# Six layer norms read moments that the writers of x leave behind, the last attention's bias is added by group, and two routines are rearranged

### Which function is being tuned?

```python
def _layernorm(x, axis=-1, eps=1e-05):
    m = jnp.mean(x, axis=axis, keepdims=True)
    v = jnp.var(x, axis=axis, keepdims=True)
    return (x - m) / jnp.sqrt(v + eps)
...
x = x + jnp.tanh(g_xattn[0]) * _L0_xattn_ref(_layernorm(x), ctx_1024, ...)   # x0: softmax heads, mask
x = x + jnp.tanh(g_ffn[0]) * _L0_ffn_ref(_layernorm(x), ...)                 # f0: 8 attention experts
x = x + jnp.tanh(g_xattn[1]) * _L1_xattn_ref(_layernorm(x), ctx_1024, ...)   # x1
x = x + jnp.tanh(g_ffn[1]) * _L1_ffn_ref(_layernorm(x), ...)                 # f1: 32 routed experts
x = x + jnp.tanh(g_xattn[2]) * _L2_xattn_ref(_layernorm(x), ctx_1024, ...)   # x2: sigmoid heads
x = x + jnp.tanh(g_ffn[2]) * _L2_ffn_ref(_layernorm(x), ...)                 # f2: 8 routed experts
x = x + jnp.tanh(g_xattn[3]) * _L3_xattn_ref(_layernorm(x), ctx_1024, ...)   # x3: mixed features, bias b_qv
x = x + jnp.tanh(g_ffn[3]) * _L3_ffn_ref(_layernorm(x), ...)                 # f3: small MLP per feature
```

### What was edited?

`load_inputs`, `head_attention` with one expert (x0, x2), `context_attention` with mix (x3) and `gather_outputs` (f1, f2) take each sequence's moments right after x is written. The six layer norms that follow these (all but those ahead of x1 and f1) call `normalise_transpose`, which finishes all moments at once, applies three sequences of four on VectorE and one on ScalarE through four buffers, and transposes as before. In x3, GpSimd adds the bias to each group at its start. For the sigmoid attention x2, the output projection stands ahead of the weighing in TensorE's slot. `invert_places` builds one f32 table by token number in place of two bf16 tables by row and by sequence, with eight buffers, and the other table is made by GpSimd and VectorE in turn.

```diff
@@ load_inputs
+                sp.sem_inc(s_moments, 2 * GB)
                 with sp.Fori(0, steps // 2) as it:
                     for par in range(2):
                         g = it * 2 + par
                         sp.wait_ge(s_tr, g + 1)
+                        sp.wait_ge(s_moments, g * GB + GB)
...
+            @block.vector
+            def _(dve):
+                with dve.Fori(0, steps // 2) as it:
+                    for par in range(2):
+                        g = it * 2 + par
+                        dve.wait_ge(s_x[par], it * 16 + 16)
+                        for j in range(GB):
+                            dve.bn_stats(core.stats[:, g * GB + j, :], x[:, g * GB + j, :]).then_inc(s_moments, 1)
...
+def normalise_transpose(nc, core, name, rows=None):
+    x, stats, mean, rstd = core.x, core.stats, core.mean, core.rstd
+    GB, KEEP, OWN = 4, 4, 3
...
+            @block.vector
+            def _(dve):
...
+                step(dve.tensor_tensor(t[1], me, mo, ALU.subtract))
+                step(dve.tensor_tensor(t[2], stats[:, :, 2], stats[:, :, 5], ALU.add))
+                step(dve.tensor_tensor(t[0], me, mo, ALU.add))
...
+                with dve.Fori(0, turns) as turn:
+                    for k in range(KEEP):
+                        g = turn * KEEP + k
+                        dve.wait_ge(s_tr, g + 1)
+                        if rows is not None:
+                            dve.wait_ge(s_row[k], turn * 16 + 16)
+                        for j in range(OWN):
+                            b = g * GB + j
+                            ins = dve.tensor_scalar(xn[k][:, j, :], x[:, b, :], mean[:, bass.ds(b, 1)],
+                                                    rstd[:, bass.ds(b, 1)], ALU.subtract, ALU.mult)
+                        ins.then_inc(s_xn_dve, 1)
+            @block.tensor
+            def _(pe):
...
+                        pe.wait_ge(s_xn_dve, g + 1)
+                        pe.wait_ge(s_xn_act, g + 1)
+                        pe.wait_ge(s_out, g + 1)
+                        for j in range(GB):
+                            mm = pe.transpose(pT[k % 2][:, j * S:(j + 1) * S], xn[k][:, j, :], core.ident[:, :])
+                        mm.then_inc(s_tr, 1)
+            @block.scalar
+            def _(act):
+                def apply(g, k, turn):
+                    act.wait_ge(s_tr, g + 1)
...
+                    for j in range(OWN, GB):
+                        b = g * GB + j
+                        ins = act.activation(xn[k][:, j, :], x[:, b, :], ACT.Identity, bias=shift[:, bass.ds(b, 1)],
+                                             scale=rstd[:, bass.ds(b, 1)])
+                    ins.then_inc(s_xn_act, 1)
+                def take(g, k):
+                    act.wait_ge(s_tr, g + KEEP + 1)
+                    act.activation(core.xnT[:, bass.ds(g * (GB * S), GB * S)], pT[k % 2][:, :], ACT.Copy).then_inc(s_out, 1)
...
@@ head_attention, TensorE's slot
+                    if live[8] and not softmax:
+                        project_out(u - 8, i, s.j % 4, None)
                     if live[4]:
                         weigh(u - 4, s.pr - 2, s.buf(4), i, (s.j - 4) % 4)
...
-                    if live[8]:
+                    if live[8] and softmax:
...
-                        project_out(u - 8, i, s.j % 4, u if live[1] and softmax else None)
+                        project_out(u - 8, i, s.j % 4, u if live[1] else None)
@@ head_attention, VectorE's update
                     dve.scalar_tensor_tensor(xb, ps_out, by, xb, ALU.mult, ALU.add).then_inc(s_upd, 1)
+                    if not staged:
+                        dve.wait_ge(s_upd, cnt(s_upd, u + 1))
+                        dve.bn_stats(core.stats[:, k, :], xb).then_inc(s_moments, 1)
@@ context_attention
+                    if live(0):
+                        xb = core.x[:, bass.ds(i * GB, GB), :] if not isinstance(i, int) else core.x[:, i * GB:i * GB + GB, :]
+                        pool.tensor_tensor(xb, xb, bias[:, :].unsqueeze(1).to_broadcast([P, GB, D]), ALU.add
+                                           ).then_inc(s_bias, 1)
...
                         if mix is None:
                             dve.wait_ge(s_pn.sem, s_pn.after(i - 2))
+                        else:
+                            dve.wait_ge(s_bias, i - 2)
...
                         ins.then_inc(s_upd.sem, 1)
+                        if mix is not None:
+                            dve.wait_ge(s_upd.sem, s_upd.after(i - 2))
+                            for b in range(GB):
+                                bb = i * GB + (b - 3 * GB)
+                                dve.bn_stats(core.stats[:, bb, :], core.x[:, bb, :]).then_inc(s_moments, 1)
...
                 if mix is not None:
-                    dve.tensor_scalar(bias[:, :], bias[:, :], coef, None, ALU.mult).then_inc(s_upd.sem, 1)
-                    dve.wait_ge(s_upd.sem, s_upd.after(steps + 1))
-                    dve.tensor_tensor(core.x[:, :, :], core.x[:, :, :],
-                                      bias[:, :].unsqueeze(1).to_broadcast([P, B, D]), ALU.add).then_inc(s_upd.sem, 1)
@@ invert_places
-    KEEP = 4
+    KEEP = 8
...
-                for n in range(N):
-                    b, k = n // 2, n % 2
+                for b in range(B):
+                    n = 2 * b
...
-                    pool.tensor_scalar(at[n % KEEP][:, :], col[:, :], high[k][:, b:b + 1], None, ALU.is_equal
-                                       ).then_inc(s_high, 1)
+                    pool.tensor_scalar(at[n % KEEP][:, :], col[:, :], high[0][:, b:b + 1], None, ALU.is_equal
+                                       ).then_inc(s_even, 1)
...
-                    dve.tensor_scalar(by_row[n % KEEP][:, :], col[:, 0:P], low[k][:, b:b + 1], own[:, 0:1], ALU.is_equal,
-                                      ALU.mult).then_inc(s_low, 1)
-                    dve.tensor_scalar(by_seq[n % KEEP][:, :], col[:, 0:P], low[k][:, b:b + 1], float(b), ALU.is_equal,
+                    if k == 1:
+                        dve.tensor_scalar(at[n % KEEP][:, :], col[:, :], high[1][:, b:b + 1], None, ALU.is_equal
+                                          ).then_inc(s_odd, 1)
+                    dve.tensor_scalar(by_low[n % KEEP][:, :], col[:, 0:P], low[k][:, b:b + 1], ids[:, b:b + 1], ALU.is_equal,
                                       ALU.mult).then_inc(s_low, 1)
...
-                    pe.matmul(ps_row[:, 0:blocks], by_row[n % KEEP][:, :], at[n % KEEP][:, :], start=n == 0, stop=n == N - 1)
-                    pe.matmul(ps_seq[:, 0:blocks], by_seq[n % KEEP][:, :], at[n % KEEP][:, :], start=n == 0, stop=n == N - 1
+                    pe.matmul(ps[:, 0:blocks], by_low[n % KEEP][:, :], at[n % KEEP][:, :], start=n == 0, stop=n == N - 1
                               ).then_inc(s_mm, 1)
@@ gather_outputs, end of VectorE's slot
+                        dve.wait_ge(s_upd.sem, s_upd.after(i))
+                        for b in range(GB):
+                            bb = i * GB + (b - GB)
+                            dve.bn_stats(core.stats[:, bb, :], core.x[:, bb, :]).then_inc(s_moments, 1)
```

More of the change, by code:

```diff
@@ L57, in __init__ @@
         self.tanh_g = sb("tanh_g", [P, 8])
+        self.stats = sb("stats", [P, B, 6])
         self.mean = sb("mean", [P, B])
@@ L94, in load_inputs @@
         pc = [core.ps(f"pc{i}", [P, GB * NC], ctx) for i in range(2)]
-        s_x, s_g, s_zero, s_ident = (core.sem(n, ctx) for n in ("li_x", "li_g", "li_zero", "li_ident"))
+        s_g, s_zero, s_ident, s_moments = (core.sem(n, ctx) for n in ("li_g", "li_zero", "li_ident", "li_moments"))
+        s_x = [core.sem(f"li_x{i}", ctx) for i in range(2)]
         s_ctx = [core.sem(f"li_ctx{i}", ctx) for i in range(2)]
@@ L109, in _ @@
                         sp.wait_ge(s_tr, g + 1)
+                        sp.wait_ge(s_moments, g * GB + GB)
                         sp.dma_start(cbuf[par][:, :, :], inp["ctx_1024"][bass.ds(g * GB, GB), :, :]
                                      .rearrange("b s d -> s b d")).then_inc(s_ctx[par], 16)
-                        sp.dma_start(x[:, bass.ds(g * GB, GB), :], xv[:, bass.ds(g * GB, GB), :]).then_inc(s_x, 16)
-                sp.wait_ge(s_x, 16 * steps)
+                        sp.dma_start(x[:, bass.ds(g * GB, GB), :], xv[:, bass.ds(g * GB, GB), :]).then_inc(s_x[par], 16)
+                for par in range(2):
+                    sp.wait_ge(s_x[par], 8 * steps)
+            @block.vector
+            def _(dve):
+                with dve.Fori(0, steps // 2) as it:
+                    for par in range(2):
+                        g = it * 2 + par
+                        dve.wait_ge(s_x[par], it * 16 + 16)
+                        for j in range(GB):
+                            dve.bn_stats(core.stats[:, g * GB + j, :], x[:, g * GB + j, :]).then_inc(s_moments, 1)
+                dve.wait_ge(s_moments, B + 2 * GB)
             @block.gpsimd
@@ L294, in _, with step, finished @@
                 act.wait_ge(s_out, steps + 2)
```

(128 more changed lines are left out.)

22 lines of the change are left out of this document (11 added, 11 removed).

### What did one profiled run look like?

The page is one execution under the profiler, slowest core; times in us unless marked ns, Lnnn a source line. Parts: engine busy times, 40 slices in busy tenths (PEclk is TensorE's granted clock), DMA queues, the critical chain, the costliest instruction groups (busy, mean ns, idle before and its releaser), DMA issues. The chain is left out here.

```text
span 5137.9 us, 151520 instructions
## 1 busy us (share of the span) xinstructions
PE 3764.6 (73%) x47525; PEld 2568.2 (50%) x47526; DVE 3130.0 (61%) x6112; ACT 2655.6 (52%) x6418; POOL 2190.1 (43%) x3399
## 2 busy tenths in 40 slices
PE   4999647999999999999998634895067558930466
PEld 2445324666666666666666521684045328930353
DVE  3445557888888888888888656222320274424277
ACT  3444425777777778877877520342057402201336
POOL 1333014555555555555554007544634055454111
PEclk9999768999999999999999765998569659965787
DMA  3222014555555555555554110663134201221101
GB/s 99 82 84 84 17 28 130 159 158 160 159 159 159 160 160 159 160 159 159 161 159 144 37 34 1 126 127 76 47 92 129 94 1 55 65 52 33 48 20 33
DMA packets 669072, 509.40 MB, mean 99 GB/s; under 512 B 117200, under 2 KB 598168, under 8 KB 668696
## 3 DMA queue, kind: packets, MB, share of 16 engines
q1 hardware_dynamic: 637560, 468.24, 31.8%
q0 software_dynamic: 17664, 36.21, 3.8%
q10 hardware_dynamic: 13728, 3.49, 0.3%
HBM read 288.62 MB, written 161.52 MB: 88 GB/s over the span
## 5 line engine op out<-in xcount | busy, mean ns | idle before, releaser
L868 DVE TENSOR_REDUCE f_rowmax<-f_ps_s 128x8 f32<-128x1024 f32 x1024 | 1221.9, 1193 | 277.5 <-PE f_ps_s L674 277.5
L798 ACT ACTIVATE f_probs<-f_ps_st 128x512 f32<-128x512 f32 x2048 | 1130.7, 610 | 373.6 <-PE f_ps_st L695 373.6
L255 PE MATMUL pT<-ident,xn 128*128 128x128 f32 x512 | 137.2, 426 | 596.6 <-ACT xn L280 470.6
L715 PE MATMUL f_ps_o<-f_probs,f_vpad 128*32 128x128 f32 x16384 | 557.2, 277 | 2.8 <-issue 2.7
L674 PE MATMUL f_ps_s<-f_kst,f_qbd 48*128 48x128 f16 x8192 | 408.4, 219 | 140.9 <-DVE f_rowmax L868 123.7
L875 DVE RECIPROCAL f_recip<-f_sums 128x128 f32<-128x128 f32 x512 | 483.4, 944 | 15.3 <-DMA f_sums<-f_o_sb 13.8
L715 PEld LDWEIGHTS f_ps_o<-f_probs,f_vpad 128*32 128x32 f32 x16384 | 418.7, 110 | 58.9 <-issue 7.6
L695 PE MATMUL f_ps_st<-f_qbd,f_kst 49*128 49x256 f16 x4096 | 400.1, 273 | 47.0 <-ACT f_probs L798 21.1
L606 POOL TENSOR_TENSOR f_o_norm<-f_o_sb,f_recip 128x128 f32<-128x128 f32 x512 | 233.9, 457 | 435.5 <-DMA f_o_sb<-f_o_sb 319.5
L255 PEld LDWEIGHTS pT<-ident,xn 128*128 128x128 f32 x512 | 92.2, 217 | 640.5 <-DVE xn L231 604.7
L674 PEld LDWEIGHTS f_ps_s<-f_kst,f_qbd 48*128 48x128 f16 x8192 | 249.3, 95 | 312.4 <-DVE f_rowmax L868 270.8
(11 more groups left out here) (330 smaller groups left out, 8529.9 us busy)
## 6 DMA issues: line engine op xcount, KB each, us to landing
f_qbd<-f_q_dram SPq DMA_DIRECT2D x512, 192.0 KB
f_kst<-f_k_dram SPq DMA_DIRECT2D x512, 96.0 KB
f_k_dram<-f_k_half SPq DMA_DIRECT2D x256, 128.0 KB, 2.2
f_q_dram<-f_q_half SPq DMA_DIRECT2D x256, 128.0 KB, 2.1
f_sums<-f_o_sb SPq DMA_DIRECT2D x512, 64.0 KB, 2.0
x_qbd<-x_q_dram SPq DMA_DIRECT2D x128, 192.0 KB
f_k_dram<-f_k_half SPq DMA_DIRECT2D x256, 64.0 KB, 2.3
f_q_dram<-f_q_half SPq DMA_DIRECT2D x256, 64.0 KB, 1.9
```

The lines of the kernel that those rows point to most:

```text
L255: mm = pe.transpose(pT[par][:, j * S:(j + 1) * S], xn[keep][:, j, :], core.ident[:, :])
L715: mm = pe.matmul(ps_o[32 * s:32 * s + 32, cols], vpad[par][i][0:NK, c, s, :], probs[n][0:NK, 2 * (c // 2) + s % 2, part:part + S], start=c ...
L798: act.activation(probs[i][0:NK, n, :], ps_st[n % 3][0:NK, :], ACT.Sigmoid if sigmoid else ACT.Exp, scale=scale).then_inc(s_prob, 1)
L868: dve.tensor_reduce(strided(rowmax[i][:, :], 4 * p, [[HEADS, P], [8, 2], [1, 2], [2, 2]]), strided(ps_s[:, :], 0, [[1024, P], [512, 2], [2 ...
```

### How fast was the old version?

| | before |
|---|---|
| time, median of 3 runs | 5149.21 us (5137.36 to 5150.36) |
| profiled execution: its time, its span | 5140.25 us, 5137.9 us |
| TensorE busy (matmul) | 3764.6 us (73%) |
| VectorE busy | 3130.0 us (61%) |
| ScalarE busy | 2655.6 us (52%) |
| GpSimd busy | 2190.1 us (43%) |
| mean granted clock of TensorE | 0.868 |

### Did it help?

The edit saved 4.7% of the run time.

The changed kernel takes 4905.05 us (median of 4 runs, 4900.98 to 4919.38) against 5149.78 us (4 runs); the ratio is 0.953, 95% interval 0.9501 to 0.956. The profiled executions have spans of 4904.6 and 5137.9 us, 233.3 us apart, and granted clocks of 0.896 and 0.868.

The account below looks back on a forecast made before the run. Each norm was taken as a stage between barriers, its loss coming off the end, and placing as bound by GpSimd. Saved 108 + 30 + 35 + 9, added 40: 142 us, to 5007, taken as 5005 us, range 4940 to 5060.

Parts of the forecast that it names:

- The norms: Six layer norms, each between barriers: 44.3 us falls to about 26 us with ready moments, 18 us saved six times, 108 us.
- Placing: In f1 and f2 GpSimd binds; with half its tables moved, VectorE binds at 1.1 us a pair, about 35 us saved.
- The gathering: In f1 and f2, moments ahead of VectorE's next indices lengthen each of 16 slots about 1 us; 30 us added for both.
- x2: ScalarE idles 65.2 us on the output projection; putting that first in TensorE's slot frees perhaps half, 30 us saved.
- x3: In stage x3 the moments add 6 us and the 8.7 us of the late bias come off.
- The strongest way to slower: Each of 384 moments, with its wait, holds VectorE 1 us on the path: 384 against 182 saved, about 5350 us; slower 0.02.

### Why the direction was right and the size too small

**The main cause.** The kernel became 245 us faster (5149.78 to 4905.05 us) because the six layer norms fell from 303.3 to 149.1 us and the two placings of tokens from 182.1 to 98.1 us: 238 us of a span that shrank by 233. The prediction named both and their mechanisms, but gave them 108 and 35 us, and its range ended at 4940 us. In the placing the mechanism held and only a price was wrong; in the norms the saving was foreseen, but the engine that sets the pace was the wrong one. Against the forecast the norms gave 46 us more, the placings 49, the gathering 28 and the last stage 15, while x2 and x3 gave 27 less.

**The norms, 154 us and not 108.** The prediction set a norm of 44.3 us against a new one of 26. It failed in two steps. The first is the cadence: it took the old 1.25 us per group of four sequences for TensorE's and carried it over as 1.3. The measured one is 0.93 us, 16 x 0.37 = 6 us less per norm. It was ScalarE's. With the sequences split two and two again, ScalarE ran without a pause at 1.36 us a group, two applications in 0.87 us and a copy in 0.60 that overlap a little, and a norm took 26.6 us instead of 21.0; the three to one split takes one application off it. In the kernel before ScalarE ran just so, beside VectorE's waits for TensorE (its timeline in the first norm; copy to copy 1.26 and 1.32 us):

```profile
84.08 0.60 ACT L268 ACTIVATE xnT<-pT 128x512 f32<-128x512 f32 x1
84.57 0.86 ACT L280 ACTIVATE xn<-x,ln_shift,rstd 128x128 f32<-128x128 f32 x2
85.34 0.58 ACT L268 ACTIVATE xnT<-pT 128x512 f32<-128x512 f32 x1
85.82 0.87 ACT L280 ACTIVATE xn<-x,ln_shift,rstd 128x128 f32<-128x128 f32 x2
86.66 0.60 ACT L268 ACTIVATE xnT<-pT 128x512 f32<-128x512 f32 x1
```

TensorE's clock moved along. Four transposes took 1.09 us all through the old norms, five of which show a granted clock of 0.50 (the lower level, 1.2 GHz), and 0.63 us in the later part of the new ones, five of which show a mean of 0.68 to 0.79, between the two levels; with two and two they took 1.09 us throughout again, at 0.50 to 0.53. The Trainium skill ("TensorE: Matmul & The Clock Gate", Part 1: The HAM clock gate) says that the clock is released by TensorE's own recent activity; the trace agrees, since denser transposes came with the higher clock.

The second step is the ruler: the old norm was measured to VectorE's last operation (85.93 us), but the next stage's first instruction came at 89.0 us, 47.5 us after the norm's start, and the new one was sized to its end.

**What the moments themselves were worth.** With the moments taken inside the new norm, 64 of them took 12.47 us and the time rose to 4946.26 us; the six norms rose by 72.6 us. So ready moments made a little under half of the norms' gain (73 of 154 us), the split between the engines about 30 us, and the rest, 51 us, falls to what is left: the small operations on all 64 sequences once (3.4 us) and not on a quarter four times, and the end of the alternation of moments and applying. That last part is a remainder; it was not tried by itself.

**Placing, 84 us and not 35.** That GpSimd bound it was right: with all 128 tables on GpSimd again, the placings took 87.3 and 79.7 us instead of 49.8 and 48.3, GpSimd busy throughout; that is 69 of the 84 us. What failed was the price of VectorE's side, 1.1 us for the three operations of a pair, for which the prediction shows no row. Single durations in the changed kernel (0.30 us and twice 0.34) still add up to 1.0 us, but the operations overlap at their ends:

```profile
3095.89 0.29 DVE L2142 TENSOR_SCALAR at<-col,high 128x160 f32<-128x160 f32 x1
3096.11 0.62 DVE L2144 TENSOR_SCALAR by_low<-col,low,ids 128x128 f32<-128x128 f32 x2
3096.62 0.29 DVE L2142 TENSOR_SCALAR at<-col,high 128x160 f32<-128x160 f32 x1
```

From one table to the next it is 0.73 us (3096.62 - 3095.89, VectorE's timeline in the first placing of the changed kernel); 64 pairs make 47 us of the 49.8. GpSimd was busy throughout too (46.4 us for its 64 tables in that stage, 0.5 us idle), so the runs don't separate which of the two binds now.

**The gathering, 2 us and not 30.** The prediction read 75.1 us of GpSimd's idle time before the indirect transfers, released by VectorE's indices, as a wait in every slot. Two waits are 72 us of it, one ahead of the first transfer of each gathering: GpSimd had had no work since the stage ahead. The timeline of GpSimd in the kernel before shows them and the regular gaps:

```profile
3549.87 0.95 POOL L2304 DMA_INDIRECT ga_y<-f_ye,ga_idx  x1 [41.19 <-DVE ga_idx L2319]
3551.12 0.95 POOL L2304 DMA_INDIRECT ga_y<-f_ye,ga_idx  x1 [0.30 <-issue]
...
4544.19 0.94 POOL L2304 DMA_INDIRECT ga_y<-f_ye,ga_idx  x1 [30.87 <-DVE ga_idx L2319]
```

GpSimd issues a transfer every 1.25 us before and after, so moments on VectorE cost next to nothing there: 0.9 and 1.3 us, gone again (169.0 and 168.6 us) with the moments taken inside the norms.

**x2, 22 us and not 30.** Right in kind: the output projection had to stand first in TensorE's slot. (TensorE was called nearly full there; its matmuls filled 208 of 280 us.) The projection put first in the kernel before, without any moments, took the stage from 280.1 to 258.3 us; ScalarE's wait for it is gone, half of the 65 us came back as a wait for the weighing. With the moments the stage took 258.0 us, so they were free there, as predicted.

**x3, 16 us longer and not 3 shorter.** The prediction took off the late bias (8.7 us), charged 6 us for the moments and nothing for the bias that GpSimd now adds in each slot. Both lie beside or on the ring update, weights, product, projection, update, and the slot grew from 6.20 to 7.28 us. With the moments taken out again and the bias left by group, the slot was 7.1 us and the stage 130.3 us; with the moments behind the product 7.1 us and 131.3 us. In both the weights ran beside GpSimd's add and took 2.2 us instead of 1.17. With the bias added at the head of the stage as well, the slot was 6.20 us with its moments in it. What moments on the ring cost without the add beside them was not run.

TensorE's clock has a share that the prediction left out. In the changed kernel it fell in five of the fifteen slots after the first output (stretch: us, busy PE, PEld, DVE, ACT, POOL, granted clock, DMA share, GB/s):

```profile
4676.86:4684.17 7.31, 5.41 (x46) 5.02 (x45) 5.29 (x17) 3.16 (x11) 2.52 (x3) 1.00 0.11 34
4684.17:4693.00 8.83, 6.93 (x46) 6.55 (x45) 5.27 (x18) 3.16 (x11) 2.41 (x3) 0.81 0.10 29
```

The five were 1.3 to 1.6 us longer than their like at 1.00, 7.5 us in all; in the kernel before none fell. The longer slots hold more waiting for TensorE (1.9 us in the first one shown, 1.0 us in a slot of 6.2 us before); that this brought the clock down was not tried by itself.

**The last stage, 15 us shorter, was not in the prediction at all.** In the profiled execution before, VectorE's first operation of the stage began 0.83 us after the first of GpSimd's row of 16 adds and lasted 19.30 us, until the row was through; in the changed kernel it began ahead of them and lasted 0.81 us. With the adds held back in the kernel before, the stage took 96.4 us instead of 109.7. In the changed kernel nobody held them back, so the order there is luck, and the profiles show a race: TensorE's first 16 matmuls took 3.65 us and not 5.32, and VectorE's operation came 3.3 us after the stage's start and not 5.0, while GpSimd's adds came after 4.6 and 4.2 us. The changed kernel's timeline:

```profile
4809.87 3.65 PE L1868 MATMUL ps_s<-xnT,mlp_in 128*64 128x512 f32 x16 [1.11 <-PEq L327]
...
4813.15 0.81 DVE L1931 TENSOR_SCALAR acc<-hid,mlp_w 128x1024 f32<-128x1024 f32 x1 [2.80 <-ACT hid L1920]
...
4814.41 3.48 POOL L1857 TENSOR_TENSOR x<-x,mlp_bias 128x512 f32<-128x512 f32 x2
```

The Trainium skill ("SBUF — State Buffer", Who interferes with whom) says that VectorE and GpSimd share a pair of ports as an exclusive lock, that a `tensor_scalar` in a mode that uses both ports, or an operation with two inputs in SBUF beside a reading GpSimd, contends for it, and that issue order decides who blocks. The trace agrees in kind, and goes further: the `tensor_scalar` waited through a row of adds, not one. It also differs: with two and two sequences in the norm, VectorE's operation began 0.93 us after the first add and took 0.89 us, so order alone doesn't decide it, and what does stays open.

**The strongest way to slower** was that each of 384 moments holds VectorE for 1 us on the path. Where they stood on a path, in x3, the slot grew by 1.08 us for four of them, the add of the bias included: at most 0.27 us a moment, apart from the clock. In loading the stage gave back 4.7 us for 64 when they were taken out, 0.07 us each; in the gathering a moment cost 0.02 us at most and in x2 nothing that shows, and in x0 the spread of 13 us between executions hides what it cost.

### What carries over to other kernels?

A pass that only reads what an earlier stage has just written can ride in that stage wherever its engine waits, and can cost time on a ring that returns to that engine within a slot: look for the ring before placing it, and for what a third engine will then run beside. A cadence at which several engines nearly meet must not be carried over as one engine's: list each engine's work per group, from start to start and not by summed durations, and ask which remains when the split changes. Before pricing a wait from its sum, see in the timeline whether it is many waits or a few.

### What did the runs show of the hardware that I had not expected?

- A VectorE `tensor_scalar` of 128x1024 f32, 0.81 us alone, lasted 19.30 us beside a row of GpSimd adds, and 0.89 us in another run with the same order; `bn_stats` of four sequences took 0.87 us beside one add of 128x512 and 0.86 us without one, while four `scalar_tensor_tensor` went from 1.17 to 2.17 us.
- In x3 the granted clock stayed at 1.00 after the first output with slots of 6.2 us, and fell to about 0.8 in five of fifteen slots when most were 7.3 us long.
- The stage f0, the same code in every kernel here, took 2056 to 2073 us between executions, and x0 483.6 to 496.5 us; comparing stage by stage showed effects of 5 us that totals of single runs don't.
